# Top-k attention: the comparison with the 64th score and the masking of the exponentials, on GpSimd or on VectorE

**Profile.** One profiled execution on the slowest core, in us unless ns is written; L12 is line 12 of the kernel. 1 busy time (PEld: TensorE's weight loads), 2 busy tenths in 40 slices (PEclk: granted clock), 3 DMA queues, 4 the chain that ended last, 5 costly groups with the idle time before them and its releaser, 6 DMA issues. The chain is left out here.

```text
span 5816.4 us, 142212 instructions
## 1 busy us (share of the span) xinstructions
PE 4978.1 (86%) x53334; PEld 3157.4 (54%) x53334; DVE 4377.8 (75%) x8359; ACT 3359.3 (58%) x7309; POOL 2731.0 (47%) x3646
## 2 busy tenths in 40 slices
PE   4775999999999998677677677675999999999997
PEld 1322666666666665334344344343666666666665
DVE  5996777676767675797997997985777777777775
ACT  2433777676767776333334334333777777777775
POOL 1222666565666664132232222222666666666663
PEclk6998999999999999786877877877999999999999
DMA  0001222222222221000000000001222222222221
GB/s 17 0 0 29 71 74 65 73 63 74 63 73 64 74 63 37 16 1 2 1 2 2 1 2 1 1 2 31 69 74 64 74 65 73 67 73 68 72 66 37
DMA packets 162572, 248.06 MB, mean 43 GB/s; under 512 B 36228, under 2 KB 56640, under 8 KB 161734
## 3 DMA queue, kind: packets, MB, share of 16 engines
q1 hardware_dynamic: 161862, 238.65, 15.6%
HBM read 36.15 MB, written 1.05 MB: 6 GB/s over the span
## 5 line engine op out<-in xcount | busy, mean ns | idle before, releaser
L929 POOL TENSOR_TENSOR f_rope<-f_rope,f_t 128x1024 f32<-128x1024 f32 x384 | 905.3, 2358 | 477.7 <-DVE f_t L843 477.7
L1760 POOL TENSOR_SCALAR tk_scores<-tk_scores,tk_m 128x408 f32<-128x408 f32 (+28 forms) x232 | 239.5, 1032 | 1150.7 <-DVE tk_m L1724 1130.3
L942 POOL TENSOR_TENSOR f_rope<-f_rope,f_rn 128x1024 f32<-128x1024 f32 x384 | 730.4, 1902 | 60.1 <-POOL f_rn L921 4.8
L479 PE MATMUL psum<-f_wqkv,f_xs 128*128 128x512 f32 x1536 | 734.1, 601 | 18.5 <-DVE f_t L843 18.3
L848 DVE TENSOR_REDUCE f_ss<-f_sq 128x16 f32<-128x1024 f32 x384 | 466.0, 1213 | 337.4 <-ACT f_sq L710 333.7
L1724 DVE MAX8 tk_m<-tk_work 128x8 f32<-128x408 f32 (+28 forms) x1624 | 674.4, 455 | 0.1
L1731 DVE MATCH_REPLACE8 tk_work<-tk_m,tk_work 128x408 f32<-128x408 f32 (+28 forms) x1392 | 620.1, 451 | 0.0
L673 ACT ACTIVATE f_kT<-psum 64x512 f32<-64x512 f32 (+1 forms) x960 | 485.3, 525 | 82.3 <-PE psum L470 72.8
L710 ACT ACTIVATE f_sq<-psum 128x1024 f32<-128x1024 f32 x384 | 393.2, 1024 | 224.9 <-PE psum L479 224.1
L865 DVE TENSOR_REDUCE f_den<-f_prob 128x16 f32<-128x1024 f32 x192 | 234.2, 1220 | 365.5 <-ACT f_prob L715 365.5
L551 PE MATMUL psum<-f_wqkv,f_xs 128*128 128x512 f32 x768 | 382.2, 622 | 112.0 <-DMA f_wqkv<-in_Wqkv 77.5
(11 more groups left out here) (238 smaller groups left out, 10177.0 us busy)
## 6 DMA issues: line engine op xcount, KB each, us to landing
f_v<-f_v_tok SPq DMA_DIRECT2D x1152, 128.0 KB, 2.4
f_v<-f_v_tok SPq DMA_DIRECT2D x768, 64.0 KB, 2.0
f_wqkv<-in_Wqkv SPq DMA_DIRECT2D x36, 512.0 KB, 5.5
f_wo<-in_Wo SPq DMA_DIRECT2D x12, 512.0 KB, 4.3
f_w<-in_W SPq DMA_DIRECT2D x12, 341.0 KB, 3.7
f_w<-in_W SPq DMA_DIRECT2D x24, 64.0 KB
tk_wkv<-in_Wkv SPq DMA_DIRECT2D x1, 1024.0 KB
out<-y_tok SPq DMA_DIRECT2D x4, 256.0 KB, 2.5
```

What stands on the lines that cost most here:

```text
L479: last = pe.matmul(psum[:, n, :], xs[:, j % 2, :], wqkv[:, INNER * which + 512 * n:INNER * which + 512 * (n + 1)], start=True, stop=True)
L929: pool.tensor_tensor(part, part, t2[:, half, :, :], ALU.add).then_inc(s[f"{name}_added"], 1)
L942: pool.tensor_tensor(part, part, rn[:, H * half:H * (half + 1)].unsqueeze(2).to_broadcast([P, H, DH]), ALU.mult).then_inc(s[f"{name}_norme ...
```

**Starting point.**

- time, median of 3 runs: 5810.39 us (5808.1 to 5818.23)
- the profiled execution's own time: 5818.23 us
- its span: 5816.4 us
- busy in the span: PE, DVE, ACT, POOL: 86%, 75%, 58%, 47%
- the groups of the top-k comparison and multiplication: on POOL, 232 instructions each
- mean granted clock of TensorE: 0.904 of full speed

**Reference program.**

```python
# x: (4, 512, 128); this stage sees the layer-normalised x, H = 16 heads, DH = 64, M = 16, TOPK = 64
def _L0_attn_b_ref(x, Wq, Wkv, pre_proj, mem_k, mem_v, Wout, bout):
    ...
    k = jnp.concatenate([jnp.broadcast_to(mem_k, (b, H, M, DH)), k], axis=2)
    v = jnp.concatenate([jnp.broadcast_to(mem_v, (b, H, M, DH)), v], axis=2)
    j = n + M
    dots = jnp.einsum('bhid,bhjd->bhij', q, k) * SCALE
    dots = jnp.einsum('bhij,hk->bkij', dots, pre_proj)
    mask_value = -jnp.finfo(dots.dtype).max
    causal = jnp.triu(jnp.ones((n, j), bool), j - n + 1)
    dots = jnp.where(causal, mask_value, dots)
    kth = jax.lax.top_k(dots, TOPK)[0][..., -1:]
    dots = jnp.where(dots < kth, mask_value, dots)
    attn = jax.nn.softmax(dots, axis=-1)
    out = jnp.einsum('bhij,bhjd->bhid', attn, v)
    out = out.transpose(0, 2, 1, 3).reshape(b, n, H * DH)
    return out @ Wout + bout

x = x + mamba(layernorm(x))
x = x + ffn(layernorm(x))        # a stack of six local-attention and feed-forward layers
x = x + _L0_attn_b_ref(layernorm(x), Wq, Wkv, pre_proj, mem_k, mem_v, Wout, bout)
x = x + ffn(layernorm(x))        # the same stack again
```

**Patch.** The comparison and the multiplication, two GpSimd instructions per unit, become one fused VectorE instruction per unit, (scores >= 64th greatest) * e, issued behind the eighth MAX8 of both units of a pair. It waits for the unit's exponentials. The semaphores between the two engines go: the eighth MAX8 no longer waits for the masking of the pair before, and the scores are no longer overwritten by the comparison. GpSimd keeps the addition of y to x, once per tile.

```diff
--- before.py
+++ after.py
@@ -1359,7 +1359,7 @@
 
     with ExitStack() as ctx:
         s = names(ctx, "tk", nc, "w_in", "mem_turned", "mem_copied", "scaled", "chosen", "zeroed", "mixer", "side_full", "side_evac",
-                  "raw_full", "raw_copied", "mixed", "copied", "m8", "removed", "kth", "kept", "neg_top", "e_done", "p_done", "turned", "turn_evac",
+                  "raw_full", "raw_copied", "mixed", "copied", "m8", "removed", "neg_top", "e_done", "p_done", "turned", "turn_evac",
                   "pv_full", "rden", "o_done", "ot_full", "ot_evac", "y_done", "added")
 
         def sb(name, shape, dt=F32):
@@ -1719,11 +1719,7 @@
                                 dve.wait_ge(s["removed"], 1 + count["removed"] - 1 + j)
                             else:
                                 dve.wait_ge(s["copied"], 1 + 2 * p + j + 1)
-                            if r == ROUNDS - 1 and selected(2 * p - 1):
-                                dve.wait_ge(s["p_done"], 1 + selected(2 * p - 1))
-                            dve.max(m8[:, j, 8 * r:8 * r + 8], src[j]).then_inc(s["kth" if r == ROUNDS - 1 else "m8"], 1)
-                        if r == ROUNDS - 1:
-                            continue
+                            dve.max(m8[:, j, 8 * r:8 * r + 8], src[j]).then_inc(s["m8"], 1)
                         count["m8"] += 2
                         for j in range(2):
                             if r < rounds - 1:
@@ -1739,6 +1735,12 @@
                             between()
                     if rounds == 1:
                         between()
+                    else:
+                        for j in range(2):
+                            dve.wait_ge(s["m8"], 1 + count["m8"] - 1 + j)
+                            dve.wait_ge(s["e_done"], 1 + 2 * p + j + 1)
+                            dve.scalar_tensor_tensor(e[:, j, 0:cols[j]], scores[:, parity, j, 0:cols[j]], m8[:, j, TOPK - 1:TOPK], e[:, j, 0:cols[j]],
+                                                     ALU.is_ge, ALU.mult).then_inc(s["p_done"], 1)
 
                 for slot in range(SLOTS + 5):
                     def between():
@@ -1752,29 +1754,11 @@
 
             @block.gpsimd
             def _(pool):
-                def select(unit):
-                    n, j = extent(unit)[0], unit % 2
-                    kept = scores[:, unit // 2 % 2, j, 0:n]
-                    pool.wait_ge(s["e_done"], 1 + unit + 1)
-                    pool.wait_ge(s["kth"], 1 + selected(unit))
-                    pool.tensor_scalar(kept, kept, m8[:, j, TOPK - 1:TOPK], None, ALU.is_ge).then_inc(s["kept"], 1)
-                    pool.wait_ge(s["kept"], 1 + selected(unit))
-                    pool.tensor_tensor(e[:, j, 0:n], kept, e[:, j, 0:n], ALU.mult).then_inc(s["p_done"], 1)
-
-                def add_y(T):
+                for T in range(B * TILES):
                     b, t = tile(T)
                     xt = k.X[:, b, PAD + P * t:PAD + P * (t + 1)]
                     pool.wait_ge(s["side_evac"], 1 + AT[("y", T)] + 1)
                     pool.tensor_tensor(xt, y[:, :], xt, ALU.add).then_inc(s["added"], 1)
-
-                for slot in range(SLOTS + 5):
-                    if slot % TILE_PAIRS == 4 and slot >= TILE_PAIRS:
-                        add_y(slot // TILE_PAIRS - 1)
-                    if slot < SLOTS:
-                        for unit in (2 * slot, 2 * slot + 1):
-                            if selects(unit):
-                                select(unit)
-
 
 
 def build(nc, a, out):
```

**Predicted.** VectorE was taken to set the pace of the top-k stage. From 5,810 us, adding 95 us of fused instructions and taking off 20 us of waiting gave 5,885 us, range 5,855 to 5,915 us.

**After the run.** The edit cost 0.89% of the run time.

The changed kernel takes 5,860.17 us (median of 4 runs, 5,858.61 to 5,865.69), beside 5,809.25 us for the kernel before on the same chip: a ratio of 1.0089, 95% interval 1.0072 to 1.0107. It is 50.9 us slower.

The account below looks back on a forecast made before the run.

Parts of the forecast that it names:

- What bounds the stage: Top-k stage, 1,586 us: VectorE, busy 1,434.65 us, sets the pace; GpSimd, busy 433.03 us, stands behind it and mostly waits.
- The price: 232 fused instructions on VectorE at MAX8's mean of 455 ns: 106 us, about 95 us after overlap.
- an estimated overlap: VectorE's instructions overlap at their ends, estimated to bring the added 106 us to about 95 us.
- The time given back: Transposes no longer wait for four GpSimd instructions per pair; 15 to 30 us of VectorE's waiting go, 20 in the sum.
- 166 us of waiting: VectorE's idle time in narrow tiles: 105.6 us before the reciprocals and 60.4 us before the scores.
- the stretch that the forecast read: A stretch of narrow tiles where VectorE is busy 17.14 of 40.00 us, with TensorE and ScalarE busy too.
- The way to the other side: Earlier transposes remove nearly all 166 us of waiting against 95 us added: about 5,740 to 5,800 us; chance of faster 0.05.

**Why the prediction had the direction and the range, and why the loss came out smaller than its sum.**

The change made the kernel slower, 5,860.17 us against 5,809.25 us, a ratio of 1.0089 (1.0072 to 1.0107); measured again, 1.0109 (1.0091 to 1.0126). The forecast was slower, 5,885 us, between 5,855 and 5,915 us.

**What bounds the stage: right.** The forecast said that VectorE sets the pace of the top-k stage and that GpSimd's work lies behind it. In a tile that begins at 408 columns VectorE was busy 140.14 of 140.20 us before and 149.60 of 149.60 us after, while GpSimd went from 39.15 to 0.41 us. With the fused instruction only in the narrow tiles the time stayed (5,809.13 us against 5,810.43 us); the loss sits in the tiles that begin at 408 and 280 columns, which grew by 62 us in a second profile of the changed kernel (38.0 and 24.2 us).

**The price: near in sum, partly by luck.** The forecast priced 232 fused instructions at 106 us by MAX8's mean and took off an estimated overlap to reach 95 us. VectorE's busy time in the stage grew from 1,434.57 to 1,529.32 us in one profile and to 1,528.99 us in the other, by 94.8 and 94.4 us. But this is the difference of two terms. From the start of each to the start of VectorE's next instruction, the fused ones took 101.6 us in both profiles, 438 ns each, so the overlap took off less than forecast; their recorded mean of 521 ns counts the overlap twice and would have made 121 us. And VectorE's other instructions got about 7 us shorter, which the forecast did not have: 6.5 us of it are the 128 negations of the row maximum (16.5 us before, 10.0 after), which GpSimd's multiplications had held up. Where masking was left out on both sides, the added instructions alone made the kernel 94.2 us slower, each against the kernel before on its own chip.

**The time given back: the step that was too small.** The forecast let 15 to 30 us of VectorE's 166 us of waiting go, and took 20. VectorE's idle time within the stage fell from 149.4 us to 118.3 us in the first profile and 105.7 us in the second, so 31 to 44 us went; in the second, 94.4 - 43.7 = 50.7 us is the growth of the stage. With masking left out altogether, so that the transposes wait for the 64th score and the exponentials alone, the kernel took 42.2 us less than before. When GpSimd did its full work beside, with nobody waiting for it, 35.4 of these 42.2 us stayed. So it was mostly GpSimd's place in the chain that had held VectorE up, and its load for a few us.

**Why it was too small.** The forecast argued that the waits sit in the narrow tiles, where TensorE and ScalarE are busy with projections and copies too. That is where they sit: 145.1 of the 149.4 us, 24.5 in the tiles that begin at 152 columns and 120.6 in the narrowest. But the two kinds differ in what holds VectorE up. In the tiles that begin at 152 columns it idled for 5.4 to 8.0 us each, before the reciprocals, and this nearly vanishes when the chain gets shorter: to 3.6 and 2.1 us for all four in the two profiles of the change, and to 1.0 us without masking, where these tiles took 304.0 us instead of 329.6. In the stretch that the forecast read, 40 us at the narrow end, VectorE was idle for over half the time, and such idle time mostly stayed: without masking the narrowest tiles lost only 9.2 of 254.6 us. One stretch with much idle time was taken for all places with some.

**The way to the other side: it did not come.** It needed nearly all 166 us of waiting to go; about a quarter went. And 17.7 of the 166 us lie in front of the stage's first MAX8, where the changed kernel waits for 17.8 us too.

**A second way in which idle time paid, not in the sum.** With the fused instructions added and GpSimd's chain as long as before, VectorE's idle time still fell by 20.3 us, as later work found it waiting less. But that kernel took 5,904.96 us, 94.5 us over before: VectorE was busy by 112.1 us more, not 94, since GpSimd worked at the same moment and the added instructions took 115.3 us instead of 101.6. The two effects of idle time overlap and do not add: the change gave back 43.7 us in its second profile, the shortened chain alone 36.3 us of idle time (149.4 to 113.1).

**The main cause of the outcome**: 102 us of fused instructions on an engine that was busy throughout in the wide tiles, less about 7 us by which its other instructions got shorter, and less 31 to 44 us of waiting, most of which was waiting behind GpSimd's four instructions per pair. The 13 us between the two profiles of the same kernel lie in the narrowest tiles and go with TensorE's granted clock: the first of these tiles took 68.0 us at 0.64 of full speed and 61.5 us at 0.76. Why the clock differed between the two executions is open. The kernel before has one profile, and its narrowest tiles ran at 0.70, so how much of its idle time the change itself took away is known only to some 10 us.

**What to carry to other kernels.**

Price work that moves onto the engine that sets the pace from the start of one instruction to the start of the next, not by the mean length in a row, and read what comes back tile by tile: with the chain shortened, tiles with 5.4 to 8.0 us of idle time gave back nearly all of it, and those with some 30 us gave back about 2 us each. A helper engine at 27% of a stage (433 of 1,584 us) is not free when a chain runs through it, but moving its work to the full engine is the dear way to shorten that chain: here it cost 102 us to win back 38 to 51. The Trainium skill, page "Perfetto Trace Analysis", section "Optimizing Scalar/DVE Operations", says that giving work of a saturated VectorE to ScalarE or even GpSimd may make sense, but that between VectorE and GpSimd a shared port may spoil it; here VectorE was saturated in the wide tiles, and the kernel with the work on GpSimd was the faster one by 50.9 us.

**What the hardware showed that was not expected.**

A fused instruction with two SBUF inputs on VectorE got longer when it ran beside GpSimd's comparison: 844 ns against 697 ns at 472 columns, 798 against 627 ns at 408, with the same operands and only GpSimd's work taken away. The second of the pair did not (706 ns at 480 columns beside GpSimd). GpSimd paid as well: its busy time in the stage was 451.03 us there and 433.03 us before. It was the multiplication that grew (1,280 ns at 472 columns, against 1,181 ns before); the comparison did not (1,460 and 1,461 ns). MAX8, which reads one tile, showed nothing: in the tiles from 408 columns its 512 instructions took 281.8 us from start to start, in the kernel before and in the one without masking. The Trainium skill, page "SBUF — State Buffer", section "Who interferes with whom", says that a VectorE instruction with two SBUF inputs contends with a GpSimd instruction that reads SBUF, that one with at most one SBUF input does not, outside the modes in which VectorE uses both of its ports, and that the contention is an exclusive lock. The trace agrees on which instructions meet. It does not agree on the size: the fused pair began at 2,476.46 us, 0.32 us into a comparison that is recorded as 1.46 us long, and the next instruction began at 2,477.85 us, 1.39 us later, where in the kernel with nothing on GpSimd such a pair is 0.15 us shorter; a wait until the comparison's end would have cost over 1 us.

A full wait does occur in the kernel before, between another pair of instructions:

```profile
2906.47 0.16 DVE L1737 TENSOR_SCALAR tk_neg_top<-tk_m 128x2 f32<-128x2 f32 x1
...
2924.47 1.28 POOL L1762 TENSOR_TENSOR tk_e<-tk_scores,tk_e 128x520 f32<-128x520 f32 x1
...
2924.72 1.05 DVE L1737 TENSOR_SCALAR tk_neg_top<-tk_m 128x2 f32<-128x2 f32 x1
```

The negation of 2 columns, 0.16 us long one pair earlier, took 1.05 us when it started 0.25 us into GpSimd's multiplication. In that kernel 19 of the 128 negations started with more than 0.2 us of a multiplication still to run, and all of them ended 23 to 26 ns behind its end; 24 started with as much of a comparison still to run, and took 147 to 202 ns. So the multiplication held the negation up for the whole of its length and the comparison did not.

The recorded mean length of VectorE's instructions also moved without any change of pace: MAX8 had 455 ns before and 486 ns in the kernel without masking, whose tiles from 408 columns took 559.3 us against 560.9. From start to start MAX8 took 701.5 and 702.2 us in the two stages. In such a row the length of one instruction is not its cost.
